# The last outputs of a four-block attention kernel, moved in halves between the lone steps of its recurrence

## What was changed

The twelve outputs of parts 0 to 2 leave the points ahead of the lone steps. Each is cut into two halves of 128 columns, and a half stands behind every third lone step, from step 4 to step 73 (`LATE_AT`). Of part 3, the first 96 rows of each batch are output in the same way, in eight halves behind steps 99 to 120 (`FULL_AT`); their state sum needs only 96 steps. The last 32 steps of all four batches are gathered in one tile of 128 columns (`last_SS`), with one product, one sum and one store; their residual rows are copied into one tile (`ends`) by four transfers from SBUF to SBUF, once the last part has left the last block. ScalarE's load of the Silu table moves from ahead of the last attention work into it, and the preload of the recurrence's inputs moves two points earlier. The semaphore `pb_in` is renamed `side_in`, which the four copies use too.

```diff
--- before.py
+++ after.py
@@ -262,8 +262,11 @@
     return {name[2:]: at for name, at in step.items() if name.startswith("n_")}
 
 
-EARLY_OUT = {POINTS["PE"] * NQ + at: outs for at, outs in {3: (0, 1), 4: (2,), 8: (3, 4), 10: (5, 6), 12: (7, 8), 15: (9, 10), 18: (11,)}.items()}
-PRELOAD_AT = POINTS["PE"] * NQ + 14
+PRELOAD_AT = POINTS["PE"] * NQ + 12
+ENDS = P // NB
+LATE_AT = {4 + 3 * n: (n // 2, n % 2) for n in range(24)}
+FULL_AT = {P - ENDS + 3 + 3 * n: (n // 2, n % 2) for n in range(8)}
+SILU_AT = POINTS["ACT"] * NQ + 9
 
 
 
@@ -443,7 +446,7 @@
 
         def early_out(i):
 
-            at = (ps[:, i // 2, :] if i < 8 else psT if i < 10 else psX[0])
+            at = (ps[:, 2, :], ps[:, 3, :], ps[:, 0, :], ps[:, 1, :], psT, psX[0])[i // 2]
             return at[:, i % 2 * D:i % 2 * D + D]
 
         def values_bank(k):
@@ -451,6 +454,7 @@
             return side[k % 2][0] if k < NT - 1 else item[1]
 
         warm = sb("warm", [P, 1])
+        ends, last_SS = nrm[0], nrm[1][:, 0:P]
 
         def first_bank(b):
 
@@ -498,7 +502,7 @@
             load_weights(3, "par1")
             load_ctx(1)
             load_x(1)
-            sp.dma_start(pb, probs.rearrange("b (k p) s -> p b k s", p=P)).then_inc(sem("pb_in"), 16)
+            sp.dma_start(pb, probs.rearrange("b (k p) s -> p b k s", p=P)).then_inc(sem("side_in"), 16)
             for b in range(2, NB):
                 load_ctx(b)
                 load_x(b)
@@ -527,14 +531,19 @@
                 sp.dma_start(Vs[G % 4][:, :, 0:l.width], vd[b, :, :, l.vcol:l.vcol + l.width]
                              ).then_inc(sem(f"v_in{G % 4}"), 16)
 
+            sp.wait_ge(sem("u_out"), NCH * NB)
+            for b in range(NB):
+                sp.dma_start(ends[b * ENDS:(b + 1) * ENDS, :], RES[P - ENDS:, (NCH - 1) * NB + b, :]).then_inc(sem("side_in"), 16)
             for i in range((NCH - 1) * NB):
                 sp.wait_ge(sem("o_row"), i + 1)
                 c, b = divmod(i, NB)
                 sp.dma_start(out[b, c * P:(c + 1) * P, :], RES[:, i, :]).then_inc(sem("o_out"), 16)
             for b in range(NB):
                 sp.wait_ge(sem("o_row"), (NCH - 1) * NB + b + 1)
-                sp.dma_start(out[b, T - P:, :], RES[:, (NCH - 1) * NB + b, :]).then_inc(sem("o_out"), 16)
-            sp.wait_ge(sem("o_out"), 16 * NT)
+                sp.dma_start(out[b, T - P:T - ENDS, :], RES[0:P - ENDS, (NCH - 1) * NB + b, :]).then_inc(sem("o_out"), 16)
+            sp.wait_ge(sem("o_row"), NCH * NB + 1)
+            sp.dma_start(out[:, T - ENDS:, :].rearrange("b t d -> (b t) d") if NB == 1 else out[:, T - ENDS:, :], ends).then_inc(sem("o_out"), 16)
+            sp.wait_ge(sem("o_out"), 16 * (NT + 1))
 
         @block.gpsimd
         def _(pool):
@@ -1019,10 +1028,13 @@
                 at_point(Q, 6)
                 if Q == 0:
                     picks()
-            nc.scalar.activation(warm[:, :], col("b32", 0), ACT.Silu)
             for f in chains.after_last():
                 chains.at(f)
-
+                if f == SILU_AT:
+                    nc.scalar.activation(warm[:, :], col("b32", 0), ACT.Silu)
+
+            nc.scalar.copy(last_SS[S3:S3 + NB, :].rearrange("p (b t) -> p b t", b=NB),
+                           w("eyeb")[S3:S3 + NB, :].unsqueeze(2).to_broadcast([NB, NB, ENDS])).then_inc(sem("picks"), 1)
             act.wait_ge(sem("e_half"), 1)
             for j in range(P):
                 act.wait_ge(sem("e_z"), j + 1)
@@ -1512,12 +1524,20 @@
             for i in range((NCH - 1) * NB):
                 dve.wait_ge(sem("o_mm"), (i | 1) + 1)
                 nc.vector.tensor_tensor(RES[:, i, :], RES[:, i, :], early_out(i), ALU.add).then_inc(sem("o_row"), 1)
-            dve.wait_ge(sem("e_r"), P)
-            nc.vector.tensor_tensor(SS[0:S3, T - P:, :], R2[0:S3, 1:, :], UT[:, T - P + 1:, :], ALU.add).then_inc(sem("e_half"), 1)
+            n = P - ENDS
+            dve.wait_ge(sem("e_r"), n)
+            nc.vector.tensor_tensor(SS[0:S3, T - P:T - ENDS, :], R2[0:S3, 1:n + 1, :], UT[:, T - P + 1:T - ENDS + 1, :],
+                                    ALU.add).then_inc(sem("e_half"), 1)
             for b in range(NB):
                 dve.wait_ge(sem("o_mm"), (NCH - 1) * NB + b + 1)
-                row = RES[:, (NCH - 1) * NB + b, :]
-                nc.vector.tensor_tensor(row, row, ps[:, b, 0:D], ALU.add).then_inc(sem("o_row"), 1)
+                row = RES[0:n, (NCH - 1) * NB + b, :]
+                nc.vector.tensor_tensor(row, row, ps[0:n, b, 0:D], ALU.add).then_inc(sem("o_row"), 1)
+            dve.wait_ge(sem("e_r"), P)
+            nc.vector.tensor_tensor(last_SS[0:S3, :].rearrange("p (b t) -> p t b", b=NB), R2[0:S3, n + 1:, :],
+                                    UT[:, T - ENDS + 1:, :], ALU.add).then_inc(sem("e_half"), 1)
+            dve.wait_ge(sem("side_in"), 16 * (1 + NB))
+            dve.wait_ge(sem("o_mm"), NCH * NB + 1)
+            nc.vector.tensor_tensor(ends, ends, psT[:, 0:D], ALU.add).then_inc(sem("o_row"), 1)
 
         @block.tensor
         def _(pe):
@@ -1885,17 +1905,34 @@
                     mm(psR[0:S3, NB:].rearrange("p (t b) -> p t b", b=NB)[:, :, NB - 1], weight, UT[:, at + 1:at + P, NB - 1],
                        start=False, stop=True, skip_group_check=True)
 
-            def early_outs(f):
+            def at_end(f):
                 if f == PRELOAD_AT:
                     last_preload(0)
-                for i in EARLY_OUT.get(f, ()):
-                    c, b = divmod(i, NB)
-                    pe.wait_ge(sem("r_ss"), c + 1)
-                    if i == 8:
-                        pe.wait_ge(sem("u_cv"), NQ)
-                    if i == 10:
-                        pe.wait_ge(sem("u_out"), NB * NCH - 1)
-                    mm(early_out(i), SS[:, c * P:(c + 1) * P, b], cm[:, :], start=True, stop=True).then_inc(sem("o_mm"), 1)
+
+            def full_out(b, half):
+
+                n = P - ENDS
+                if b == 0 and half == 0:
+                    pe.wait_ge(sem("o_row"), (NCH - 1) * NB)
+                    pe.wait_ge(sem("e_half"), 2)
+                ins = mm(ps[0:n, b, half * P:(half + 1) * P], SS[:, T - P:T - ENDS, b], cm[:, half * P:(half + 1) * P],
+                         start=True, stop=True)
+                if half:
+                    ins.then_inc(sem("o_mm"), 1)
+
+            def late_out(i, half):
+
+                c, b = divmod(i, NB)
+                if i == 0 and half == 0:
+                    pe.wait_ge(sem("r_ss"), NCH - 1)
+                    pe.wait_ge(sem("u_ev_dve"), 2 * NQ)
+                    pe.wait_ge(sem("u_out"), NB * NCH)
+                if i == 8 and half == 0:
+                    pe.wait_ge(sem("u_cv"), NQ)
+                ins = mm(early_out(i)[:, half * P:(half + 1) * P], SS[:, c * P:(c + 1) * P, b], cm[:, half * P:(half + 1) * P],
+                         start=True, stop=True)
+                if half:
+                    ins.then_inc(sem("o_mm"), 1)
 
             def state_step(c, j, by_32=False):
                 n = c * P + j
@@ -1970,7 +2007,7 @@
                 scan(2 * f)
                 chains.at(f)
                 scan(2 * f + 1)
-                early_outs(f)
+                at_end(f)
 
             chains = Chains(chain_of, POINTS["PE"])
             for Q in range(NQ + 1):
@@ -2009,10 +2046,13 @@
                     ins = mm(psR[r:r + 32, NB * j:NB * (j + 1)], W[0:S3, a3 + r:a3 + r + 32], R2[0:S3, j, :], start=False,
                              stop=True, skip_group_check=True)
                 ins.then_inc(sem("e_z"), 1)
-            pe.wait_ge(sem("o_row"), (NCH - 1) * NB)
-            pe.wait_ge(sem("e_half"), 2)
-            for b in range(NB):
-                mm(ps[:, b, 0:D], SS[:, T - P:, b], cm[:, :], start=True, stop=True).then_inc(sem("o_mm"), 1)
+                if j in LATE_AT:
+                    late_out(*LATE_AT[j])
+                if j in FULL_AT:
+                    full_out(*FULL_AT[j])
+            pe.wait_ge(sem("picks"), 2)
+            pe.wait_ge(sem("e_half"), 3)
+            mm(psT[:, 0:D], last_SS[0:S3 + NB, :], cm[:, :], start=True, stop=True).then_inc(sem("o_mm"), 1)
 
 
 def kernel(**inputs):
```

More of the change, by code:

```diff
@@ L560, in sum_probs @@
             def sum_probs():
-                pool.wait_ge(sem("pb_in"), 16)
+                pool.wait_ge(sem("side_in"), 16)
                 nc.gpsimd.tensor_tensor(pbs, pb[:, :, 0, :], pb[:, :, 1, :], ALU.add).then_inc(sem("mod_pb"), 1)
```

## The computation

```python
# four attention blocks in a row on x (4 batches, 512 rows, 256 wide); the last ends in a recurrence
x = L0(x, ctx, mask)        # mamba2 block, then cross attention, 8 heads
x = L1(x, ctx, ctx)         # cross attention, 8 heads, and a feed-forward layer
x = L2(x, ctx)              # cross attention, 16 heads
# L3:
x = x + mha(layernorm(x), layernorm(ctx))
U = (layernorm(x) @ W_in.T + b_in) @ Bmat          # (4, 512, 64)
def step(s, u_t):
    s = silu(s @ A.T) + u_t
    return (s, s)
_, states = lax.scan(step, zeros((4, 64)), U.transpose(1, 0, 2))
x = x + einsum('tbs,sh->bth', states, Cmat)
return x + (program_probs.mean(axis=1) @ W_prog.T + b_prog)[:, None, :]
```

## Baseline

| | |
|---|---|
| median of 3 runs | 1422.95 us (1422.67 to 1423.09) |
| profiled execution, its own time | 1422.86 us |
| its span | 1421.2 us |
| TensorE busy over the span | 1301.6 us (92%) |
| VectorE, ScalarE busy | 1051.9 us (74%), 1034.3 us (73%) |
| granted TensorE clock, in 40 equal slices | 9 tenths or more in the first 38, 5 tenths in the last two |
| first lone step, last lone step's Silu ends | at 1344.95 us, at 1413.85 us |

### Its profile

The page is one execution under the profiler, slowest core; times in us unless marked ns, Lnnn a source line. Parts: engine busy times, 40 slices in busy tenths (PEclk is TensorE's granted clock), DMA queues, the critical chain, the costliest instruction groups (busy, mean ns, idle before and its releaser), DMA issues.

```text
span 1421.2 us, 36574 instructions
## 1 busy us (share of the span) xinstructions
PE 1301.6 (92%) x13656; PEld 979.1 (69%) x13656; DVE 1051.9 (74%) x2340; ACT 1034.3 (73%) x3180; POOL 203.8 (14%) x313
## 2 busy tenths in 40 slices
PE   7999999998999889999989999998899999889855
PEld 6787766666676556778766777776677777667633
DVE  4776777866788888778888877888888788888500
ACT  4556687866787778778777877887787778778532
POOL 2000121110001430000053000005300000350000
PEclk9999999999999999999999999999999999999955
DMA  9222230003121112222111211310112121110100
GB/s 315 79 100 83 79 118 1 1 1 134 47 91 59 35 62 86 61 61 74 48 32 61 91 46 46 91 61 31 61 61 75 46 84 38 62 31 31 46 1 16
DMA packets 69887, 90.47 MB, mean 64 GB/s; under 512 B 5520, under 2 KB 58896, under 8 KB 69328
## 3 DMA queue, kind: packets, MB, share of 16 engines
q1 hardware_dynamic: 69600, 87.87, 19.1%
q0 software_dynamic: 112, 0.26, 0.1%
HBM read 71.33 MB, written 16.78 MB: 62 GB/s over the span
## 4 chain that ended last, share of the span: by engine, by line
PE 75%; DVE 9%; ACT 8%; issue 5%; DMA 1%; SPq 0%; POOL 0%; ACTq 0%; DVEq 0%
PE ps L1530 21%; PE ps L1931 12%; PE ps L1960 10%; PE ps L1544 8%; PE ps L1537 8%; DVE arena L1472 3%; PE ps L2009 3%; PE ps L1914 3%; ACT arena L962 2%; ACT arena L969 2%; PE ps L1612 2%; PE ps L1768 2%; PE ps L1749 2%; ACT R L1029 2%; DVE arena L1128 2%
## 5 line engine op out<-in xcount | busy, mean ns | idle before, releaser
L962 ACT ACTIVATE arena<-ps,nmax 128x512 f32<-128x512 f32 x640 | 435.6, 687 | 4.4 <-DVE nmax L1455 1.7
L1530 PE MATMUL ps<-W,arena 128*128 128x128 f32 x2896 | 426.5, 281 | 8.8 <-ACT arena L962 3.6
L1530 PEld LDWEIGHTS ps<-W,arena 128*128 128x128 f32 x2896 | 319.6, 143 | 143.2 <-issue 110.5
L969 ACT COPY arena<-ps 128x512 f32<-128x512 f32 x320 | 187.4, 586 | 157.3 <-PE ps L1530 154.1
L1449 DVE TENSOR_REDUCE nmax<-ps 128x1 f32<-128x512 f32 x320 | 208.5, 685 | 87.5 <-PE ps L1931 51.3
L1472 DVE COPY arena<-ps 128x512 f32<-128x512 f32 x320 | 213.5, 687 | 31.1 <-PE ps L1530 21.9
L1960 PE MATMUL ps<-arena 128*32 128x128 f32 x5120 | 172.9, 276 | 36.7 <-ACT arena L969 36.0
L1931 PE MATMUL ps<-W,arena 32*128 32x512 f32 x1280 | 182.5, 637 | 18.2 <-DVE arena L1472 14.3
L1455 DVE TENSOR_REDUCE nmax<-ps 128x2 f32<-128x1024 f32 x160 | 193.8, 1211 | 0.3
L1960 PEld LDWEIGHTS ps<-arena 128*32 128x32 f32 x5120 | 130.0, 109 | 68.0 <-ACT arena L969 64.2
L552 POOL TENSOR_TENSOR st<-st,W 128x1 f32<-128x1 f32 x80 | 44.4, 555 | 831.9 <-DVE st L1059 824.2
(11 more groups left out here) (254 smaller groups left out, 1693.7 us busy)
## 6 DMA issues: line engine op xcount, KB each, us to landing
W<-keys SPq DMA_DIRECT2D x48, 512.0 KB, 3.6
arena<-values SPq DMA_DIRECT2D x48, 512.0 KB, 5.0
keys<-W SPq DMA_DIRECT2D x16, 448.0 KB, 3.0
values<-W SPq DMA_DIRECT2D x16, 448.0 KB, 3.6
W<-keys SPq DMA_DIRECT2D x16, 256.0 KB, 2.8
arena<-values SPq DMA_DIRECT2D x16, 256.0 KB, 3.3
W<-in_pack SPq DMA_DIRECT2D x1, 3180.0 KB, 10.0
CX<-in_ctx SPq DMA_DIRECT2D x4, 512.0 KB, 12.0
```

Of the source, the lines that this page charges most:

```text
L962: nc.scalar.activation(Pr[:, a, :], ps[:, a, :], ACT.Exp, bias=nmax[:, u % 32:u % 32 + 1], accum_out=den[:, u % 32:u % 32 + 1]).then_inc(s ...
L969: nc.scalar.copy(PT[:, (4 * Q + a) % 8, :, :].rearrange("p k n -> p (k n)"), psT).then_inc(sem("u_ev_act"), 1)
L1530: ins = nc.tensor.transpose(dst[:, k * P:(k + 1) * P], src[:, k * P:(k + 1) * P], ident)
```

## Forecast, written ahead of the run

Bound by a serial chain of 128 lone steps: 1422.95 us, less 2.9 ahead and 2.8 plus 0.4 behind, gives about 1416.9; with 3 saved by the clock, 1.2 and 2.4 spent on halves, 1417.5 us, range 1412 to 1428.

## On the chip

Change in run time: +0.57%.

The changed kernel takes 1431.19 us (median of 4, 1430.81 to 1431.31) against 1423.01 us before; the ratio is 1.0057, with a 95% interval of 1.0045 to 1.0068. Its profiled span is 1429.4 us against 1421.2 us.

What follows compares the result with a forecast made beforehand.

Steps and rivals of the forecast that it cites:

- The price of a half product: Between lone steps: each half product overruns TensorE's idle time by some 0.3 us at half clock, 0.05 us at full.
- The clock: In the lone steps: it decides the cost of the halves; held at full throughout, 5 us more go, about 1413.5 us.
- likeliest case: Lone steps: clock holds for 24 halves (3 us saved, 1.2 spent), then falls; last 8 cost 2.4 us; 1417.5 us.
- Ahead of the lone steps: Before the lone steps: removing twelve early outputs, with smaller waits and the moved table load, saves 2.9 us.
- the first place named: Ahead of the lone steps, product of L1530: could start when ACT's copy ends, 1331.82, but starts at 1333.02; 1.2 us.
- the second place: Ahead of the lone steps, product of L1860: could start at 1336.68 but starts at 1337.92; 1.2 us.
- Behind the last step: After the last lone step: one of four products remains, saving 2.8 us; the smaller sum gives some 0.4 us.
- The other side: Lone steps: halves too thin to hold the clock, all 32 overrun, about 1426.5 us; chance of slower 0.26.

## Looking back

### Why the prediction was wrong

The prediction was 1417.5 us, faster with a chance of 0.56, in a range of 1412 to 1428 us. The kernel became 8 us slower, to 1431.2 us, because the outputs now stand inside a chain in which only one thing runs at a time: of 128 lone steps, 24 are longer by 0.43 us and 8 by 0.35 us, 13.1 us in all, against 3.6 us won ahead of them and 1.2 us at the end. With the twelve outputs of the first three parts put back ahead of the lone steps the kernel took 1424.8 us; with only those moved and the old end kept, 1429.4 us.

- **The price of a half product, the step that failed most.** At half clock the prediction let a half product of 128 columns overrun TensorE's 0.27 us of idle time in a step by 0.2 us, and by 0.3 us with its weights; at the full clock by 0.05 us. It costs 0.43 us (0.35 us with 96 rows) and 0.32 us. The idle time hid none of its columns: at 1.2 GHz a product of 256 columns costs 0.84 us and one of 128 columns 0.43 us, nearly the whole 0.47 us that the prediction gave to the columns. The weights, sized at 0.1 us without a row, are what fills the idle time, as far as the rows show: the two loads of 128 weight columns for one fp32 product span 0.54 us at either clock, twice the idle time, and the next step's own weights come in order behind them. With the outputs cut into quarters of 64 columns a product still cost 0.31 us and the kernel took 1436.4 us; with whole products of 256 columns it took 1430.9 us. The Trainium skill (TensorE: Matmul & The Clock Gate, "LDWEIGHTS (loading the stationary operand)") says that a load's time goes with the number of weight columns; by that rule, the trace agrees in direction: with 96 in place of 128 the two loads span 0.43 us in place of 0.54 us, and the step is 0.08 us shorter with the same 128 moving columns.
- **The clock.** The prediction's likeliest case had the half products hold TensorE's clock at 2.4 GHz while the first 24 go. It was granted 1.00 up to 1344 us, when one of them had gone, and 0.50 from then on. With a half product behind each of the first 24 steps, TensorE showed busy for 2.00 of 2.00 us before the fall and 4.00 of 4.00 us after it, and the clock still fell, about 3.2 us after the first lone step; that kernel took 1431.2 us too. Weight loads took 3.02 of those 4.00 us, so a full busy share in the profile does not say how densely columns went through. In the traces of all eight kernels the clock fell 1.1 to 3.2 us after the first lone step, with outputs between the steps or without. Even a held clock would not have saved the forecast: 24 x 0.32 us is 7.7 us, where 1.2 us was forecast, and more than the 3 us it would have given back on the steps. What would have kept the clock at 2.4 GHz stays open.
- **Ahead of the lone steps.** Forecast 2.9 us, measured 3.6 us. The outputs did hold the chain. At the first place named it now runs 1.3 us earlier, not because a product waits for ScalarE's copy, as the prediction read it, but because that product stands right behind the one before it; at the second place 1.2 us more are won, and 1.1 us at three later places. With the outputs put back ahead and the Silu table load left at its new place the lone steps began as late as before, so the moved load brings nothing beside the outputs; what it brings without them was not run.
- **Behind the last step.** Forecast 3.2 us less, measured 1.2 us less. Three products and the longer sum did go, but gave 2.8 us. The prediction put the store at no change, and it gave 1.6 us back: the one that now writes 32 rows for each of four batches kept SyncE waiting 2.7 us in place of 1.4 us and took 0.70 us to issue in place of 0.33 us. Cut in four stores, the wait was 1.2 us. The Trainium skill (DMA: Bandwidth & Descriptors, "Why a DMA increments its semaphore by 16 and not by 1") says that a transfer is spread over the largest number of DMA engines, up to 16, that divides the slowest dimensions of both patterns; here that dimension of the output is 4, and by that rule four engines carried it. The trace agrees, with a busy share of 0.28 of the 16 engines and some 90 GB/s for this store against up to 0.99 and 260 GB/s and more for the 128-row stores of before.
- **The other side.** The prediction did name what happened, with 1426.5 us for it: the clock falls as before and all 32 half products overrun. It was 4.7 us short: 3.5 us from the price of a half and 2.0 us from behind the last step, 1.6 us of them the store, less 0.7 us from ahead. The wrong choice was to hold this for the less likely case, with no row that showed the clock held by thin work.

### What to carry to other kernels

Idle time of an engine inside a serial chain is room only for work that fits with its weight loads and ends before the chain's next turn; price it as the longer step minus the bare step, at the clock of that stretch, and multiply by the count. Here the same outputs cost 3.8 us where other work overlapped them and 10.3 us in a chain with nothing beside it, and cutting it finer does not help once each piece pays its own weights. When the end of a kernel is shortened, look at the last store too: merging several into one can make the remaining one slower, here through a pattern of four blocks where there were 128 rows.

### What the runs showed of the hardware

- Two fp32 weight loads of 68 x 128 spanned 0.54 us at a granted clock of 1.00 and at 0.50, and the step around them 0.82 and 0.97 us; 128 moving columns more cost 0.41 us at the lower level (0.84 against 0.43 us), 64 fewer saved only 0.12 us (0.43 against 0.31 us).
- TensorE showed busy for 4.00 of 4.00 us with a granted clock of 0.50 the whole time, and for 2.00 of 2.00 us just before the grant fell.
- One store of 128 KB with four blocks of 32 rows on the output's side had a last wait of 2.7 us at some 90 GB/s; the same bytes in four stores 1.2 us, and a store of 128 rows of one batch 1.4 us.
